# The first projection's weights loaded in the setup stage, and three VectorE instructions for each gate in place of five

### Which function is being tuned?

```python
mod = (_silu(L0_c) @ L0_wmod).reshape(L0_c.shape[0], 6, 1, -1)
sa, ca, ga, sb, cb, gb = (mod[:, 0], ..., mod[:, 5])
ga = (2 * (ga >= 0) - 1) * jnp.maximum(jnp.abs(ga), 0.25)
gb = (2 * (gb >= 0) - 1) * jnp.maximum(jnp.abs(gb), 0.25)
h = _layernorm(x, axis=-1) * (1 + ca) + sa
x = x + ga * _L0_attn_ref(h, W_q, W_k, W_v, ...)
h = _layernorm(x, axis=-1) * (1 + cb) + sb
x = x + gb * _L0_ffn_ref(h, ...)
...                     # layer 1: the same with linear attention and other experts
```

### What does the change do?

The tile of q, k and v weights moves out of project0 into a scope of its own (`first_wqkv`) that is opened ahead of setup and closed behind project0. SyncE issues its three transfers in setup, behind x, and waits for all four there (`x_in` at 64). In project0 the transfers, the semaphore `w_in` and both waits on it are gone. In setup the gate takes three instructions: sign becomes +0.5 or -0.5, gate becomes 4 * sign * value, which is twice the absolute value, and the row becomes max(gate, 0.5) * sign. `sign` and `gate` have two slots each. The shift or scale instruction stands between the first and the second of the three. `row_used` is signalled by the second gate instruction, and a wait at the end holds VectorE until the last row is written. Setup has two semaphores more (11), project0 one less (17).

```diff
--- before.py
+++ after.py
@@ -161,7 +161,7 @@
                     pool.sem_clear(sem)
 
 
-def setup(nc, core, X, consts, cT, wmod):
+def setup(nc, core, X, consts, cT, wmod, wT, w_first):
 
     with stage(nc, "setup") as s:
         w = s.sb("wmod_sb", [P, 2, DC, 6 * D], F32)
@@ -169,13 +169,13 @@
         e = s.sb("c_exp", [P, 2, DC, B], F32)
         silu = s.sb("c_silu", [P, 2, DC, B], F32)
         wide = s.sb("c_wide", [P, 2, DC, B, P], F32)
-        sign = s.sb("gate_sign", [P, D], F32)
-        gate = s.sb("gate_abs", [P, D], F32)
+        sign = s.sb("gate_sign", [P, 2, D], F32)
+        gate = s.sb("gate_abs", [P, 2, D], F32)
         ps_row = [s.ps(f"ps_row{i}", [P, GROUP]) for i in range(4)]
         ps_pre = s.ps("ps_pre", [P, 2, 2 * DC, B])
-        x_in, small_in, w_in, c_exp, steps, silu_ok, row_ok, row_used, pre_ok = (
+        x_in, small_in, w_in, c_exp, steps, silu_ok, row_ok, row_used, pre_ok, sign_ok, rows_ok = (
             s.sem(n) for n in ("x_in", "small_in", "w_in", "c_exp_ok", "setup_steps", "silu_ok", "row_ok",
-                               "row_used", "pre_ok"))
+                               "row_used", "pre_ok", "sign_ok", "rows_ok"))
         block = s.engines()
         units = [(layer, b, half) for layer in range(2) for b in range(B) for half in range(2)]
 
@@ -187,7 +187,9 @@
             for layer in range(2):
                 sp.dma_start(w[:, layer], wmod[layer].rearrange("(k p) n -> p k n", p=P)).then_inc(w_in, 16)
             sp.dma_start(core.x[:], X.rearrange("b (t p) d -> p (b t) d", p=P)).then_inc(x_in, 16)
-            sp.wait_ge(x_in, 16)
+            for n in range(3):
+                sp.dma_start(w_first[:, n], wT[n].rearrange("(k p) n -> p k n", p=P)).then_inc(x_in, 16)
+            sp.wait_ge(x_in, 64)
 
         @block.scalar
         def _(act):
@@ -215,16 +217,20 @@
                 psum, row = ps_row[n % 4], core.rows[:, layer, b]
 
                 at = 0 if half == 0 else D
-                link(dve.tensor_scalar(sign[:], psum[:, at:at + D], 0.0, 2.0, ALU.is_ge, ALU.mult))
-                link(dve.tensor_scalar(sign[:], sign[:], -1.0, None, ALU.add))
-                link(dve.tensor_tensor(gate[:], psum[:, at:at + D], sign[:], ALU.mult))
-                link(dve.tensor_scalar(gate[:], gate[:], 0.25, None, ALU.max))
-                link(dve.tensor_tensor(row[:, GATE_A if half == 0 else GATE_B], gate[:], sign[:], ALU.mult))
+
+                dve.tensor_scalar(sign[:, n % 2], psum[:, at:at + D], 0.0, 0.5, ALU.is_ge, ALU.subtract)\
+                    .then_inc(sign_ok, 1)
                 if half == 0:
-                    last = dve.tensor_copy(row[:, SHIFT_B], psum[:, D:2 * D])
+                    dve.tensor_copy(row[:, SHIFT_B], psum[:, D:2 * D])
                 else:
-                    last = dve.tensor_scalar(row[:, SCALE_B], psum[:, 0:D], 1.0, None, ALU.add)
-                last.then_inc(row_used, 1)
+                    dve.tensor_scalar(row[:, SCALE_B], psum[:, 0:D], 1.0, None, ALU.add)
+                dve.wait_ge(sign_ok, n + 1)
+                dve.scalar_tensor_tensor(gate[:, n % 2], sign[:, n % 2], 4.0, psum[:, at:at + D], ALU.mult, ALU.mult)\
+                    .then_inc(row_used, 1)
+                dve.wait_ge(row_used, n + 1)
+                dve.scalar_tensor_tensor(row[:, GATE_A if half == 0 else GATE_B], gate[:, n % 2], 0.5,
+                                         sign[:, n % 2], ALU.max, ALU.mult).then_inc(rows_ok, 1)
+            dve.wait_ge(rows_ok, len(units))
 
         @block.tensor
         def _(pe):
@@ -283,14 +289,13 @@
         step(b, last, b + 1, last + 1 if b + 1 < B else None)
 
 
-def project0(nc, core, wT, qk_parts, v_rows):
+def project0(nc, core, w, qk_parts, v_rows):
 
 
 
 
 
     with stage(nc, "project0") as s:
-        w = s.sb("wqkv", [P, 3, DC, DQ], F32)
         stats = s.sb("stats", [P, GT, 6], F32)
         mv = s.sb("mean_var", [P, GT, 2], F32)
         rstd = s.sb("rstd", [P, GT], F32)
@@ -305,9 +310,9 @@
         ps_o = [s.ps(f"ps_o{i}", [P, GROUP]) for i in range(RING)]
         QK = 2 * DQ // P
         OUTS = QK + GT
-        names = ("w_in", "steps", "var_ok", "std_ok", "normed_ok", "turned", "hT_ok",
+        names = ("steps", "var_ok", "std_ok", "normed_ok", "turned", "hT_ok",
                  "out_ok", "out_used", "hi_ok", "rest_ok", "mid_ok", "parts_ok")
-        (w_in, steps, var_ok, std_ok, normed_ok, turned, hT_ok, out_ok, out_used, hi_ok,
+        (steps, var_ok, std_ok, normed_ok, turned, hT_ok, out_ok, out_used, hi_ok,
          rest_ok, mid_ok, parts_ok) = (s.sem(n) for n in names)
         stored = [s.sem(f"stored{i}") for i in range(SLOTS)]
         v_stored = s.sem("v_stored")
@@ -317,10 +322,6 @@
 
         @block.sync
         def _(sp):
-            for n in range(3):
-                sp.dma_start(w[:, n], wT[n].rearrange("(k p) n -> p k n", p=P)).then_inc(w_in, 16)
-            sp.wait_ge(w_in, 48)
-
             for slot in range(SLOTS):
                 sp.sem_inc(stored[slot], 16)
             sp.sem_inc(v_stored, 16)
@@ -412,7 +413,6 @@
         @block.tensor
         def _(pe):
             pe.sem_inc(out_ok, 1)
-            pe.wait_ge(w_in, 48)
 
             def turn(g):
                 pe.wait_ge(normed_ok, g + 1)
@@ -2343,8 +2343,10 @@
     outputs = nc.dram_tensor("experts1_out", (S + 1, D), F32, kind="Internal").ap()
     with ExitStack() as ctx:
         core = Core(nc, ctx)
-        setup(nc, core, X, consts, (cT0, cT1), (wmod0, wmod1))
-        project0(nc, core, (wq0, wk0, wv0), qk_parts, v_rows)
+        with stage(nc, "first") as s:
+            w_first = s.sb("wqkv", [P, 3, DC, DQ], F32)
+            setup(nc, core, X, consts, (cT0, cT1), (wmod0, wmod1), (wq0, wk0, wv0), w_first)
+            project0(nc, core, w_first, qk_parts, v_rows)
         attention0(nc, core, qk_parts, v_rows, oT, sums)
         attention0_out(nc, core, oT, sums, (lq1, lk1, lq2, lk2), rms_scale, wo0)
         scores = core.sb("scores", [P, T, NE], F32)
```

### What did one profiled run look like?

How to read it: one execution, slowest core, us unless ns; L and a number is a source line. 1 busy time by engine, 2 the same in 40 slices (tenths; PEclk the granted TensorE clock), 3 DMA queues, 4 the chain that set the end, 5 groups by cost and what they waited for, 6 DMA issues and landing times. The chain is left out here.

```text
span 4079.1 us, 84288 instructions
## 1 busy us (share of the span) xinstructions
PE 3494.4 (86%) x27311; PEld 1870.2 (46%) x27311; DVE 2409.2 (59%) x5524; ACT 1599.8 (39%) x3266; POOL 1706.1 (42%) x1117
## 2 busy tenths in 40 slices
PE   6868999999999999999999967527999579895993
PEld 3322444444444444444444446524555345554562
DVE  3448777777777777777777347673111666666013
ACT  2322666666666666666666621101221321111110
POOL 1221665655656566656566644002443231110203
PEclk8987999999999999999999978557999789995997
DMA  4441111111111111111111031104332100001333
GB/s 156 145 141 41 35 42 43 35 46 42 34 46 36 41 42 35 47 36 41 44 35 46 11 119 65 43 0 119 78 80 52 43 15 0 1 0 50 115 113 93
DMA packets 229279, 224.88 MB, mean 55 GB/s; under 512 B 88722, under 2 KB 198547, under 8 KB 222739
## 3 DMA queue, kind: packets, MB, share of 16 engines
q1 hardware_dynamic: 213522, 194.33, 16.1%
q0 software_dynamic: 15360, 25.44, 3.2%
HBM read 138.58 MB, written 80.35 MB: 54 GB/s over the span
## 5 line engine op out<-in xcount | busy, mean ns | idle before, releaser
L635 POOL TENSOR_TENSOR attention_probs<-attention_probs 128x1024 f32<-128x1024 f32 (+2 forms) x640 | 1228.8, 1920 | 868.6 <-PE attention_ps_o L772 868.6
L665 ACT ACTIVATE attention_probs<-attention_ps_s 128x512 f32<-128x512 f32 (+3 forms) x2560 | 1197.7, 538 | 838.2 <-PE attention_ps_s L747 466.1
L695 DVE TENSOR_REDUCE attention_chunk_max<-attention_ps_m 128x1 f32<-128x512 f32 x1536 | 1005.5, 686 | 247.4 <-PE attention_ps_m L793 245.3
L793 PE MATMUL attention_ps_m<-attention_k_stack,attention_q_stack 96*128 96x512 bf16 (+3 forms) x2560 | 878.4, 358 | 43.2 <-DMA attention_v_head<-v_rows 33.9
L743 PE MATMUL attention_ps_s<-attention_q_stack,attention_k_stack 99*128 99x512 bf16 (+3 forms) x2560 | 798.5, 351 | 40.3 <-issue 27.2
L772 PE MATMUL attention_ps_o<-attention_probs,attention_v_head 128*32 128x256 f32 (+1 forms) x9728 | 640.5, 366 | 0.7 <-ACT attention_probs L665 0.4
L691 DVE CUSTOM_DVE_ANT_0 attention_ps_m<-attention_ps_m,attention_mask_wide 128x128 f32<-128x128 f32 (+3 forms) x1024 | 500.2, 498 | 219.3 <-PE attention_ps_m L793 201.7
L793 PEld LDWEIGHTS attention_ps_m<-attention_k_stack,attention_q_stack 96*128 96x128 bf16 x2560 | 243.6, 97 | 458.4 <-DVE attention_chunk_max L695 184.0
L783 PE MATMUL attention_ps_o<-attention_probs,consts 128*32 128x256 f32 (+1 forms) x5120 | 415.5, 360 | 0.4 <-POOL attention_probs L635 0.4
L772 PEld LDWEIGHTS attention_ps_o<-attention_probs,attention_v_head 128*32 128x32 f32 x9728 | 264.4, 109 | 273.6 <-issue 111.2
L743 PEld LDWEIGHTS attention_ps_s<-attention_q_stack,attention_k_stack 99*128 99x128 bf16 x2560 | 247.5, 98 | 306.1 <-ACT attention_probs L665 144.7
(11 more groups left out here) (278 smaller groups left out, 3935.2 us busy)
## 6 DMA issues: line engine op xcount, KB each, us to landing
qk_parts<-project_parts SPq DMA_DIRECT2D x64, 384.0 KB, 3.0
heads_out<-attention_results_sb SPq DMA_DIRECT2D x256, 64.0 KB
out_heads<-heads_out SPq DMA_DIRECT2D x8, 2048.0 KB, 7.9
experts_w<-in_f_w SPq DMA_DIRECT2D x16, 1024.0 KB, 8.4
attention_q_stack<-qk_parts SPq DMA_DIRECT2D x32, 384.0 KB
attention_k_stack<-qk_parts SPq DMA_DIRECT2D x32, 384.0 KB
experts_w<-in_e_w SPq DMA_DIRECT2D x24, 512.0 KB, 4.7
v_rows<-project_v SPq DMA_DIRECT2D x8, 1024.0 KB, 4.0
```

The costliest lines, as they stand in the source:

```text
L635: pool.tensor_tensor(probs[:, to, :, lo:], probs[:, to, :, lo:], probs[:, k % RING_P, :, lo:], ALU.add).then_inc(pair_ok, 1)
L665: act.activation(probs[:, k % RING_P, a, left(k):], ps_s[(2 * k + a) % RING_S][:, left(k):], ACT.Exp, scale=float(DH) ** -0.5).then_inc(pr ...
L695: last = dve.tensor_reduce(to, ps_m[m % RING_M][:, 0:w], AX.X, ALU.max)
L793: pe.matmul(ps_m[m % RING_M][:, 0:w], qs[at][0:STACK, a, jq * P:(jq + 1) * P], ks[at][0:STACK, a, c * GROUP:c * GROUP + w], start=True, st ...
```

### How fast was the old version?

| what | value |
|---|---|
| time, median of 3 runs | 4081.42 us (4077.68 to 4083.18) |
| profiled execution, its own time | 4081.09 us |
| its span | 4079.1 us |
| TensorE busy | 3494.4 us (86%) |
| VectorE busy | 2409.2 us (59%) |
| ScalarE busy | 1599.8 us (39%) |
| GpSimd busy | 1706.1 us (42%) |

### Did it help?

About level: a run takes 0.30% less time than it did.

The changed kernel took 4069.8 us (median of 7 runs, 4063.8 to 4077.1) beside 4083.2 us of the kernel before (7 runs, 4077.7 to 4084.6): ratio 0.9970, 95% interval 0.9959 to 0.9982. That is 12.2 us less by the means, and 7.3 to 16.7 us by the interval. The forecast was 7.7 us less, 4073.7 us. The kernel was run twice more among the experiments, with more runs each: 6.1 us less (12 runs, ratio 0.9984, interval 0.9973 to 0.9994) and 6.8 us less (11 runs, 0.9980, 0.9970 to 0.9989). Weighted by their runs the three differences of means give (7 x 12.2 + 12 x 6.1 + 11 x 6.8) / 30 = 7.8 us. Single executions of one kernel lie up to 22 us apart (4071.3 to 4093.0 for the kernel before, in the comparison with the largest scatter), so a difference of a few us needs that many of them.

What follows compares the result with a forecast made beforehand. VectorE's gate arithmetic, then late weights, were taken to bound the start. Gates 5.2, barrier -0.13 and +0.06, weights 2.56 summed to 7.7 us less: 4073.7 us, with 8 in 10 runs from 4068.5 to 4079.5.

Steps and rivals of the forecast that it cites:

- What bounds: Setup and project0's start: VectorE's gate arithmetic, then the late v weights, hold TensorE's first transpose, one behind the other.
- Gates: Setup: VectorE's unit falls from 2.38 to 1.62 us, under TensorE's 1.72; its end moves from 43.54 to 38.3, gaining 5.2.
- drained case: Rival, setup: VectorE drains between instructions, unit 1.98 us, setup ends at 40.4, total 4075.8 us; chance 0.06.
- Barrier: Between setup and project0: two more semaphore clears on GpSimd cost 0.13 us; one fewer in project0 gives 0.06 back.
- Weights: Setup: weights issued behind x land at 29.6 us, so project0's first transpose waits for VectorE alone; gains 2.56 us.
- held back: Rival, setup: the moved weights delay the modulation weights, everything 3.9 us later, gain 3.8, total 4077.6 us; chance 0.03.
- Clock: Project0's start: TensorE's clock returns at the same place of the work, taken as zero; bounds 2.4 gained, 2.0 lost.
- The sum: Whole kernel: 5.2 - 0.13 + 0.06 + 2.56 = 7.7 us less; everything from project0 on keeps its order and shifts.
- More gain: Rival, project0 and later stages: early clock return or later stages meeting the clock elsewhere add gain; about 4070.5 us; chance 0.20.
- slower case: Rival, 3400 to 4079 us: lower granted TensorE clock eats the gain from 1.5 points on; 4090 with three; chance 0.04.

Runs made afterwards that it cites:

- both_warm: The changed kernel plus two extra TensorE matmuls at setup's end and four at project0's start, results unread; ratio to the kernel before 1.0006 (11 runs).
- both_pad24: The changed kernel plus 24 semaphore increments that nobody waits for, on TensorE at attention0's start; 4087.1 us, ratio to the kernel before 1.0017.
- both_fill: The changed kernel plus two extra TensorE matmuls ahead of the next transposes in each project0 group but the last; 4079.4 us, ratio to the kernel before 0.9992.
- three kernels with both kinds of fillers: The changed kernel with the extra matmuls of both_fill and both_warm, alone, with 208 and with 80 increments on TensorE; ratios to the kernel before 1.0010, 0.9968, 0.9938.
- before_fill: The kernel before plus two extra TensorE matmuls ahead of the transposes in project0's groups; ratio to the kernel before 1.0011 (11 runs).

### Why was the prediction right, and where it was not?

*What bounds.* Gates, then weights, one behind the other: shown by the traces of the two kernels with one part each, 5.5 and 2.75 us at the first transpose. Their totals, 5.3 and 1.3 us, agree within what runs scatter, and the second alone would not tell itself from nothing.

*Gates.* The unit at TensorE's 1.72 us, VectorE's end at 38.3: measured 1.71 and 38.29. The fused instructions took 0.41 to 0.43 us, the lower bound, not the 0.485 that I took from the nearest row; since the unit is bound by TensorE, this moves nothing but the last unit. That the end fits to a hundredth is luck: TensorE ended its units at 20.70 + 16.01 = 36.71 and not at 36.52, and the last unit took 1.54 us and not 1.70. The drained case did not come: instructions without a wait started 0.34 us apart with a duration of 0.42. The Trainium skill, page "VectorE: DVE Perf Modes", section "The DRAIN you can't avoid", adds that a next instruction that is not held starts earlier, and the prediction's reading of the rule left this out. That leaving out semaphores saves nothing, as the section has it, is not so here: with a wait for the predecessor the distance was 0.46 and 0.44, without one 0.34 and 0.33, and the measurement decides.

*Barrier.* The 11 clears started from 38.7 to 39.4 us, and VectorE's first instruction of project0 stood 1.68 us behind its last of the setup, 1.76 before: the two clears more cost nothing that can be seen. That term (0.13) was too large.

*Weights.* Landed at 29.8 where 29.6 was forecast, and 2.6 us gained. The modulation weights were not held back: 13.89 against 13.98. One thing was overlooked: issuing the q weights kept SyncE for 15.4 us, from 4.29 to 19.65, while x was still on its way (it landed at 25.8). It cost nothing here, because SyncE had nothing else to issue.

*Clock.* This is the step that missed. The prediction put the return in the same place of the work, and its scatter at 2.4 us less to 2.0 more around one return. The return itself came 1.5 us of work later, at a price of 0.8, inside these bounds. But the clock falls again at project0's borders, six times in the kernel before's profile and four times in the changed one's. The sum's sentence that everything from project0 on "shifts" left this out, though a rival spoke of the clock in later stages. In the first profile it gave 2.5 of the 4.9 us beyond 7.9, up to attention0; where the 3.0 behind attention0 come from, and what made the first measurement 12.2, no run shows. The surplus did not come again: the two later measurements gave 6.1 and 6.8.

*Rivals.* "More gain" described the first measurement, and three measurements together don't bear it out. The slower case was sought in the clock of the last stages. The runs show a real one that I did not see: 24 instructions added on TensorE ahead of attention0 can cost 9 to 15 us (both_warm and both_pad24 against the changed kernel, each by its difference to before). The change escapes it: it adds no instruction to TensorE's stream, and its attention0 was as long as before.

The forecast of 7.7 us and the 7.8 us of the three measurements together agree better than the single measurements do among themselves, and that closeness is partly luck.

### What carries over to other kernels?

Where two waits stand one behind the other on the path, price them apart and run them apart: here each was worth its own length, and neither hid the other. When a local fix shows in its stage and not in the total, compare the pace of the untouched stages first, by matmuls in a fixed stretch and by the stalls put down to "issue". Before judging an edit that changes the number of instructions on the engine that bounds a long loop, move that loop by a few harmless instructions and see what the place alone is worth; here it was more than the edit.

### What did the runs show of the hardware?

- The place of a loop's code can set how long TensorE stands still in it, waiting for nothing that the profile shows. 0, 128 and 256 instructions of shift gave a stall of some 3.4 us at each border of attention0's loop; 24 gave a second of some 2 us in most rounds; 48 gave one of 6.8 on average, 7.2 at the longest. Other shifts were not run. The page of the kernel before lists 227 instruction packets of 3.72 MB together on one queue (16.4 KB each) and 170 of 1.38 MB on another (8.1 KB each). Which of them serves TensorE, and what size an instruction has, no run measured.
- A transfer issued behind a large one on the same queue can hold the issuing engine: 15.36 us for the q weights behind x, against 0.46 us for the v weights in the kernel before, when x had long landed.
- TensorE's granted clock fell behind idle stretches of 3 us in some executions and stayed in others. Two matmuls in the gap kept it at 1.00 from 60 to 250 us in both_fill and in the three kernels with both kinds of fillers, while in before_fill two falls remained.
